# Graph propagation: the first 512 columns of adj^T are loaded first, summed on TensorE and kept on the chip; the first four row tiles of adj are no longer loaded

## The chip, the cores and the metric

The kernel runs on one core of a Trainium2 chip. The metric is the device time of one execution in microseconds (us). The changed part is the first stage of four, the graph propagation (`gcn_propagate`), which takes the first quarter of the time.

## The reference, cut to what matters

With `x` of 4096 tokens by 128 features and `adj` a 4096 x 4096 matrix in float32, the stage computes `x = x + gcn(layernorm(x), adj, W)`:

```python
d_inv_sqrt = jnp.sum(A_tilde, axis=1) ** (-0.5)
A_norm = d_inv_sqrt[:, None] * A_tilde * d_inv_sqrt[None, :]
return jax.nn.relu(A_norm @ H @ W)
```

The row sums of `adj` have to be known before a token can enter the product: token j is scaled by `d_inv_sqrt[j]`. Three further stages (a slice mixer, an attention over the pattern `adj > 0`, a mixture of experts) follow; they use a byte mask of `adj^T > 0` that this stage makes on its way.

## The kernel before

The host hands the kernel `adj` and also `adjT`, its transpose. N = 4096, P = 128, so NT = 32 tiles of 128 tokens; BANK = 512 columns, NB = 8 PSUM banks, GROUP = 4 tiles per bank. The product is accumulated in all eight PSUM banks at once (`gcn_acc`, 128 features x 4096 tokens): tile t adds `y(t)^T @ adjT[tile t, :]`, that is eight matmuls of 128x512, one to a bank (L484; L498 for the last two tiles). In float32 each matmul is two instructions in the trace. `y(t)` is the normalised token tile, scaled by its root of the row sum, with its feature 0 replaced by ones (the weights L447 make up for it). So row 0 of each PSUM bank adds up columns of `adjT`, which are row sums of `adj`, over the tiles done so far.

Where the row sums come from:

- `load_rows(t)` (L333, SyncE) loads the row tile t of `adj` in two or three pieces into a ring of three slots (L338), and ScalarE sums each piece (L361).
- `natural_start(t)` (L244) says from which column on. For the four tiles of group s = 0 it is all 4096 columns. For group s > 0 it is column 512 s - 128 on; the columns before that come out of row 0 of bank s, which is finished first in tile 4s - 2 and which `read_strip(s)` (L393) transposes and copies into `below`.
- `scaled_tokens(t)` (L403, VectorE) adds the parts, ScalarE takes a root (L364), VectorE inverts it and writes `y(t)` (L417, L420) into one of two buffers; from tile 2 on that waits until the product of tile t - 2 is done.

The columns: `load_cols(t)` (L340) loads `adjT` tile t as two halves of 2048 columns, 1 MiB each, into a ring that holds two tiles. A half is loaded anew once TensorE has used it and VectorE has made its mask from it (`keep_mask`, L423, one instruction of 128x2048 a half). `bank_order` puts bank s first in tile 4s - 2 and last in tile 4s - 1.

SyncE issues every transfer of the stage in one order: the slice mixer's small weights (L209), `x` in four quarters (L331), the rows of tile 0, the propagation weights (L348, L349), then for each t the rows of t + 1 and the columns of t. VectorE first prepares the slice mixer's weights (`SliceWeights`, whose words lie in the last four tiles of the mask and whose product goes through bank 0), takes the statistics of all 32 token tiles (L436, L146 to L153), and then runs, for each t, `scaled_tokens(t + 1)` and `keep_mask(t)`. TensorE goes through the tiles in order. In the tail, tiles 30 and 31 are interleaved bank by bank with evacuation (L369), projection by the weights (L471), ReLU (L377) and the addition to `x` (L455).

Of the kernel before, what the change touches and what calls it, by code (L numbers as in the profile page):

```python
# [16 lines left out]
F32 = mybir.dt.float32  # L17
# [9 lines left out]
P = 128  # L27
N = 4096
# [147 lines left out]
class SliceWeights:  # L176
# [5 lines left out]
    def __init__(self, core, st):  # L182
        self.core = core
        words = core.mask[:, NT - 4:NT, :].rearrange("p t n -> p (t n)").bitcast(F32)
# [35 lines left out]
    def multiply(self, pe):  # L220
        nc, acc = self.core.nc, self.core.acc
        pe.wait_ge(self.prepared, 1)
        for h in range(H):
            last = nc.tensor.matmul(acc[:, 0, h * G:(h + 1) * G], self.w_x[:, h, :], self.w_sliceT, start=True, stop=True)
        last.then_inc(self.multiplied, 1)

    def read_products(self, dve, own):
        core, nc, acc = self.core, self.core.nc, self.core.acc
        wc = core.wc[:, :].rearrange("p (h g) -> p h g", h=H)
        products = acc[:, 0, :].rearrange("p (h g) -> p h g", h=H)  # L230
# [28 lines left out]

def bank_order(t):  # L260

    order = list(range(NB))
    if t % GROUP == GROUP - 2 and t < NT - 2:
        s = t // GROUP + 1
        order.sort(key=lambda c: (c // 4 != s // 4, c != s, c))
    if t % GROUP == GROUP - 1 and t < NT - 1:
        s = t // GROUP + 1
        order.sort(key=lambda c: (c // 4 == s // 4, c == s, c))
    return order
# [7 lines left out]
def gcn_propagate(core, st):  # L277
# [3 lines left out]
    adj_cols = core.args["adjT"].rearrange("(t p) (h c) -> t h p c", p=P, h=2)  # L281
# [3 lines left out]
    cols = st.sb("cols", [P, 4, HALF])  # L285
    slices = SliceWeights(core, st)
# [9 lines left out]
    strip = core.mask[0:32, NT - 5, 0:4 * BANK].bitcast(F32)  # L296
    rows_in = [st.sem(f"rows_in{k}") for k in range(SLOTS)]
    cols_in = [st.sem(f"cols_in{k}") for k in range(4)]
    rows_summed = st.sem("rows_summed")
# [21 lines left out]

    with st.block() as block:
# [4 lines left out]
        @block.sync  # L327
        def _(sp):
            slices.load(sp)
            for k in range(4):  # L330
                sp.dma_start(core.x[:, 8 * k:8 * k + 8, :], x_parts[:, 8 * k:8 * k + 8, :]).then_inc(x_in[k], 16)  # L331

            def load_rows(t):  # L333
                for k, (lo, hi) in enumerate(row_pieces(t)):
                    n = FIRST_PIECE[t] + k
                    if n >= SLOTS:
                        sp.wait_ge(rows_summed, n - SLOTS + 1)
                    sp.dma_start(rows[:, n % SLOTS, 0:hi - lo], adj_rows[t][:, lo:hi]).then_inc(rows_in[n % SLOTS], 16)  # L338

            def load_cols(t):  # L340
                for k in range(2):
                    if t >= 2:
                        sp.wait_ge(cols_masked, 2 * (t - 2) + k + 1)
                        sp.wait_ge(cols_used, 2 * (t - 2) + k + 1)
                    sp.dma_start(cols[:, 2 * (t % 2) + k, :], adj_cols[t, bank_order(t)[4 * k] // 4]).then_inc(cols_in[2 * (t % 2) + k], 16)

            load_rows(0)
            sp.dma_start(core.gcn_w[:, :], core.args["L0_gnn_W"]).then_inc(w_in, 16)  # L348
            sp.dma_start(core.gcn_w0[:, :], core.args["L0_gnn_W"][0, :].partition_broadcast(P)).then_inc(w_in, 16)  # L349
            for t in range(NT):  # L350
                if t + 1 < NT:
                    load_rows(t + 1)
                load_cols(t)

        @block.scalar
        def _(act):
            for t in range(NT):
                for k, (lo, hi) in enumerate(row_pieces(t)):
                    n = FIRST_PIECE[t] + k
                    act.wait_ge(rows_in[n % SLOTS], 16 * (n // SLOTS + 1))  # L360
# [29 lines left out]
        def _(dve):  # L390
            own = core.own(dve)

            def read_strip(s):  # L393

                dve.wait_ge(strip_done, s)
# [7 lines left out]
            def scaled_tokens(t):  # L403

                dve.wait_ge(rows_summed, FIRST_PIECE[t + 1])
                s, n = t // GROUP, len(row_pieces(t))
                if t % GROUP == 0 and s:
                    read_strip(s)
                parts = [part_sum[:, t, k:k + 1] for k in range(n)] + ([below[:, t:t + 1]] if s else [])
                total = core.rowsum[:, t:t + 1]  # L410
                if len(parts) == 3:
# [19 lines left out]
            nc.vector.memset(y[:, :, 0:1], 1.0)  # L431
            slices.prepare(dve, own)
            for k in range(4):
                dve.wait_ge(x_in[k], 16)
                for t in range(8 * k, 8 * k + 8):
                    ins = nc.vector.bn_stats(core.stats[:, t, :], core.x[:, t, :])  # L436
                if k == 0:
                    slices.read_products(dve, own)
            own(ins)
            token_statistics(nc, dve, own, core.stats, mean, var_eps)  # L440
            scaled_tokens(0)
            for t in range(NT):
                if t + 1 < NT:
                    scaled_tokens(t + 1)
                if t == 2:
                    dve.wait_ge(w_in, 32)
                    nc.vector.tensor_tensor(core.gcn_w[:, :], core.gcn_w[:, :], core.gcn_w0[:, :], ALU.subtract).then_inc(w_ready, 1)  # L447
                keep_mask(t)
                if t == NT - 2:
# [14 lines left out]
        def _(pe):  # L464
# [8 lines left out]

            pe.wait_ge(slices.read, 1)
            for t in range(whole):
                pe.wait_ge(y_ready, t + 1)
                for k, c in enumerate(bank_order(t)):
                    if k % 4 == 0:
                        pe.wait_ge(cols_in[2 * (t % 2) + k // 4], 16 * (t // 2 + 1))
                    s = t // GROUP + 1  # L480
                    if t % GROUP == GROUP - 1 and c == s:

                        pe.wait_ge(strip_read, s)
                    last = nc.tensor.matmul(acc[:, c, :], y[:, t % 2, :], cols[:, 2 * (t % 2) + k // 4, (c % 4) * BANK:(c % 4 + 1) * BANK],  # L484
                                            start=t == 0, stop=t % GROUP == GROUP - 2 and c == s,
                                            skip_group_check=GROUP * c - 2 < t)
                    if t % GROUP == GROUP - 2 and c == s:
                        last.then_inc(strip_done, 1)
                    if k % 4 == 3:
                        last.then_inc(cols_used, 1)  # L490
            pe.wait_ge(y_ready, NT)
            for k in range(NB + AHEAD + 1):
# [1811 lines left out]
```

## Time and profile before

| | us |
|---|---|
| median of 3 runs | 1123.11 |
| lowest and highest | 1119.97, 1123.44 |
| the profiled execution, its own time | 1120.78 |
| its span in the trace | 1119.0 |
| DMA traffic over the span | 200.80 MB |
| granted TensorE clock, mean | 0.973 |
| TensorE, VectorE, ScalarE busy | 1000.3, 776.4, 583.0 |

The profile shows one execution. Line numbers (L484) are those of the kernel before. PE is TensorE, PEld its weight loads, DVE VectorE, ACT ScalarE, SP SyncE. A row gives the instructions of a group, their busy time, and what ended the idle time of the engine before them. The clock is a share of the full 2.4 GHz. 1.8 us lie between the span and the execution's own time.

### The profile page before, as it was taken

What the parts mean: (1) busy time and instruction counts of PE and PEld (TensorE: products, weight loads), DVE (VectorE), ACT (ScalarE), POOL (GpSimd) and SP (SyncE); (2) the same over time, 40 slices, a digit from 0 to 9 for tenths busy, and PEclk for the clock granted to TensorE, in tenths of its full rate; (3) what the DMA queues carried; (4) which work ended last, traced back from release to release, by engine and by line L of the source; (5) the groups of instructions that cost most, each with busy time, mean ns of one, the idle gap of its engine ahead of it and who ended that gap; (6) DMA issues with size and microseconds to landing.
All of it is one profiled execution on the core that took longest, in us unless ns stands there. A gap on an engine that the chain in (4) does not pass through costs nothing. (4 is left out here: it accounts for less than half of the span.)

```text
span 1119.0 us, 11788 instructions
## 1 busy us (share of the span) xinstructions
PE 1000.3 (89%) x3976; PEld 503.1 (45%) x3980; DVE 776.4 (69%) x1219; ACT 583.0 (52%) x1057; POOL 27.8 (2%) x44
## 2 busy tenths in 40 slices
PE   1787889999789888779999999899999999999997
PEld 1333333444456767524444443344444444445554
DVE  4333344544699664889898999998876599957643
ACT  4444433221589542775555554547656666645564
POOL 0000000000010010100000000000000020000000
PEclk9999999999899898979999999999999999999999
DMA  8999999998343385400000000000000999448784
GB/s 286 418 420 421 419 417 419 419 401 287 120 159 114 136 294 215 160 1 0 1 1 1 1 1 1 0 1 1 0 1 0 340 171 216 132 150 296 278 312 170
DMA packets 75074, 200.80 MB, mean 179 GB/s; under 512 B 7013, under 2 KB 21381, under 8 KB 66566
## 3 DMA queue, kind: packets, MB, share of 16 engines
q1 hardware_dynamic: 69158, 185.63, 43.9%
q0 software_dynamic: 5856, 14.42, 5.9%
q8 instruction: 32, 0.52, 0.2%
q14 instruction: 28, 0.23, 0.1%
HBM read 140.26 MB, written 17.83 MB: 141 GB/s over the span
## 5 line engine op out<-in xcount | busy, mean ns | idle before, releaser
L1766 PE MATMUL late_psum<-att_z,keep_x 128*128 128x512 f32 x1024 | 456.3, 601 | 15.7 <-DVE att_z L1562 11.4
L1533 ACT ACTIVATE att_z<-rows_r_rows,attn_token 128x2048 f32<-128x2048 f32 x127 | 265.8, 2094 | 196.4 <-PE late_psum L1766 196.4
L1562 DVE SCALAR_TENSOR_TENSOR att_z<-att_z,attn_token,masked_mask 128x2048 f32<-128x2048 f32 x127 | 297.1, 2345 | 44.1 <-ACT att_z L1533 42.6
L1766 PEld LDWEIGHTS late_psum<-att_z,keep_x 128*128 128x128 f32 x1024 | 191.8, 191 | 260.9 <-issue 230.5
L484 PE MATMUL gcn_acc<-gcnp_cols,gcnp_y 128*128 128x512 f32 x480 | 215.9, 607 | 43.2 <-DMA gcnp_cols<-in_adjT 41.5
L484 PEld LDWEIGHTS gcn_acc<-gcnp_cols,gcnp_y 128*128 128x128 f32 x480 | 91.2, 194 | 167.3 <-issue 163.1
L361 ACT ACTIVATE gcnp_rows<-gcnp_rows 128x1344 f32<-128x1344 f32 (+7 forms) x56 | 75.8, 1353 | 148.4 <-DMA gcnp_rows<-in_adj 148.0
L427 DVE TENSOR_SCALAR masked_mask<-gcnp_cols 128x2048 uint8<-128x2048 f32 x64 | 77.0, 1221 | 19.7 <-DMA gcnp_cols<-in_adjT 19.6
L1571 DVE TENSOR_SCALAR att_lower<-att_z,attn_token 128x2048 uint8<-128x2048 f32 x64 | 82.2, 1286 | 6.5
L2009 ACT ACTIVATE mlp_hT<-late_psum,masked_mask 128x64 f32<-128x64 f32 x256 | 56.1, 328 | 36.7 <-PE late_psum L2145 36.4
L2054 DVE COPY mlp_rows<-late_psum 128x256 f32<-128x256 f32 x64 | 27.1, 423 | 46.3 <-PE late_psum L2136 36.2
L595 ACT ACTIVATE rows_r_rows<-slig_logits,slig_neg_top 128x64 f32<-128x64 f32 x256 | 54.2, 370 | 6.1 <-DVE slig_neg_top L633 6.1
L412 DVE SCALAR_TENSOR_TENSOR keep_rowsum<-gcnp_part_sum,gcnp_below 128x1 f32<-128x1 f32 x16 | 3.5, 220 | 46.6 <-ACT gcnp_rows L361 46.4
L678 PE MATMUL slig_logits<-keep_wc,rows_r_rows 128*128 128x512 f32 x64 | 32.3, 629 | 3.6 <-ACT rows_r_rows L588 3.6
L686 PE MATMUL slig_gath<-rows_r_rows,slice_sw 128*128 128x128 f32 x256 | 32.9, 284 | 2.0 <-DVE slice_sw L642 2.0
L1729 PE MATMUL late_psum<-att_lower,attn_weigh 128*6 128x512 fp8e4 x256 | 33.1, 379 | 0.0
L1729 PE MATMUL late_psum<-masked_mask,attn_weigh 128*3 128x512 fp8e4 x256 | 33.0, 379 | 0.0
L686 PEld LDWEIGHTS slig_gath<-rows_r_rows,slice_sw 128*128 128x128 f32 x256 | 31.5, 201 | 2.7 <-DVE slice_sw L642 2.7
L2136 PE MATMUL late_psum<-mlp_picked,mlp_hT 128*64 128x256 f32 x240 | 32.5, 392 | 0.0
L2136 PE MATMUL late_psum<-mlp_picked,mlp_h0T 128*64 128x256 f32 x224 | 29.4, 384 | 1.5 <-DMA mlp_picked<-masked_mask 1.5
L2145 PE MATMUL late_psum<-keep_ident,mlp_rows 128*128 128x128 f32 x128 | 26.3, 287 | 4.7 <-DVE mlp_rows L2054 4.7
L1333 PE MATMUL scat_out_ps<-keep_wc,scat_swT 128*128 128x128 f32 x192 | 24.1, 287 | 4.8 <-DMA scat_swT<-swT_scratch 4.8
(328 smaller groups left out, 855.0 us busy)
## 6 DMA issues: line engine op xcount, KB each, us to landing
gcnp_cols<-in_adjT SPq DMA_DIRECT2D x64, 1024.0 KB, 10.5
mlp_picked<-masked_mask SPq DMA_DIRECT2D x60, 512.0 KB, 3.5
masked_mask<-in_L_ffn_WrT SPq DMA_DIRECT2D x2, 4096.0 KB, 19.7
masked_mask<-masked_mask POOLq DMA_DIRECT2D x2, 4096.0 KB, 39.1
gcnp_rows<-in_adj SPq DMA_DIRECT2D x12, 672.0 KB, 8.6
gcnp_rows<-in_adj SPq DMA_DIRECT2D x8, 928.0 KB, 10.3
gcnp_rows<-in_adj SPq DMA_DIRECT2D x8, 800.0 KB, 12.0
scat_swT<-swT_scratch SPq DMA_DIRECT2D x12, 512.0 KB, 4.8
```

Source lines behind the costliest of these rows:

```text
L361: nc.scalar.activation(rows[:, n % SLOTS, 0:hi - lo], rows[:, n % SLOTS, 0:hi - lo], ACT.Copy, accum_out=part_sum[:, t, k:k + 1]).then_inc ...
L427: nc.vector.tensor_scalar(core.mask[:, t, h * HALF:(h + 1) * HALF], cols[:, 2 * (t % 2) + k, :], 0.0, MARK, ALU.is_gt, ALU.mult).then_inc( ...
L484: last = nc.tensor.matmul(acc[:, c, :], y[:, t % 2, :], cols[:, 2 * (t % 2) + k // 4, (c % 4) * BANK:(c % 4 + 1) * BANK], start=t == 0, st ...
L595: ins = nc.scalar.activation(e[:, b, k * G:(k + 1) * G], logits[:, b, k // H, (k % H) * G:(k % H + 1) * G], ACT.Exp, bias=neg_top[:, b, k: ...
L686: nc.tensor.matmul(gath[:, g, :], sw[:, m % 2, at:at + P], xn[:, m, q, :], start=False, stop=False)
L1533: nc.scalar.activation(z[:, n % RING, :], core.r_rows[:, half * HALF:(half + 1) * HALF], ACT.Relu, scale=core.token[:, j, LOW:LOW + 1], bi ...
L1562: nc.vector.scalar_tensor_tensor(out=zn, in0=zn, scalar=core.token[:, j, HIGH:HIGH + 1], in1=core.mask[:, j, half * HALF:(half + 1) * HALF ...
L1571: nc.vector.tensor_scalar(lower[:, at:at + HALF], z[:, n % RING, :], core.token[:, j, MARK_HIGH:MARK_HIGH + 1], MARK, ALU.is_gt, ALU.mult) ...
L1729: last = nc.tensor.matmul(core.psum[at:at + w.shape[1], SUM_BANKS[half][k // 2], :], w, byte.bitcast(F8), start=False, stop=j == NT - 1)
L1766: last = nc.tensor.matmul(core.psum[:, ACC_BANKS[p][half][k], :], core.x[:, j, :], z[:, n % RING, k * BANK:(k + 1) * BANK], start=j == 0, ...
L2009: ins = nc.scalar.activation(hT[l][:, t % 2, k, part], back_ps[:, l, k * P + s * TOK:k * P + (s + 1) * TOK], ACT.Relu, bias=bias[:, l, k, ...
L2136: ins = mm(layer_ps[s * TOK:(s + 1) * TOK, l, 0:HID], h, weights[:, k * HID:(k + 1) * HID], start=k == 0, stop=k == KH - 1)
```

## The change

The row tiles 0 to 3 of `adj` are no longer loaded. In their place SyncE asks, right after the first quarter of `x`, for the columns 0 to 511 of all 32 tiles of `adjT`: seven transfers of four tiles, one of three, and one of the last tile, in pieces of 2 KiB. Tile t's part lies in the first 2 KiB of mask tile t + 1 (the mask isn't written yet), the last one in a buffer of its own. They are kept until tile t has used them, so `load_cols` loads only columns 512 to 4095, in pieces of 2048 and 1536 columns.

The sums of these columns are the whole row sums of tokens 0 to 511. TensorE makes them with a weight matrix whose first column is ones: two matmuls for each of the first seven groups; VectorE adds up the other two tiles of each of these groups (six additions of 128x1024) and TensorE takes that in two matmuls; then four for the last group. The result stands in row 0 of bank 0 and is read by `read_strip(0)`.

The order of SyncE's transfers is new: weights, `x` quarter 0, kept columns, columns of tiles 0 and 1, rows of tile 4, `x` quarters 1 to 3, propagation weights, columns of tile 2, rows of tile 5, then the columns of tile 3 and so on; from tile 5 on the rows of t + 1 and the columns of t, as before. The rows of tile 4 wait for `strip_done`, since the additions and the slice mixer's weights now use the rows' ring. VectorE takes the statistics of token tiles 8 to 31 while tiles 4 to 6 compute. `keep_mask(t)` has three instructions, and waits for the end of tile t - 1, whose kept columns it overwrites.

```diff
 def natural_start(t):
     s = t // GROUP
-    return s * BANK - P if s else 0
+    return s * BANK - P
 def row_pieces(t):
+    if t < GROUP:
+        return []
...
+PIECES = ((1, 5), (5, 8))
+REST = N - BANK
 def bank_order(t):
...
+    parts = [list(range(*PIECES[p])) for p in piece_order(t)]
     if t % GROUP == GROUP - 2 and t < NT - 2:
+        parts[0].sort(key=lambda c: (c != s, c))
+        return parts[0] + [0] + parts[1]
     if t % GROUP == GROUP - 1 and t < NT - 1:
+        parts[1].sort(key=lambda c: (c == s, c))
+    return [0] + parts[0] + parts[1]
...
-    cols = st.sb("cols", [P, 4, HALF])
+    cols = st.sb("cols", [P, 2, REST])
+    first_cols = core.args["adjT"].rearrange("(t p) c -> p t c", p=P)
+    kept_last = st.sb("kept_last", [P, BANK])
+    ones_row = st.sb("ones_row", [P, P])
+    slices = SliceWeights(core, st, row_words[:, 0:PIECE])
+    sums = row_words[:, PIECE:PIECE + 2 * BANK].rearrange("p (k c) -> p k c", k=2)
...
+    def kept(t):
+        return core.mask[:, t + 1, 0:4 * BANK].bitcast(F32) if t < NT - 1 else kept_last[:, :]
+    def kept_pair(t):
+        return core.mask[:, t + 1:t + 3, 0:4 * BANK].bitcast(F32)
...
                     n = FIRST_PIECE[t] + k
+                    if n == 0:
+                        sp.wait_ge(strip_done, 1)
+                        sp.wait_ge(slices.read, 1)
...
-            load_rows(0)
+            load_x(0)
+            for g in range(NT // GROUP):
+                t = GROUP * g
+                n = GROUP if t + GROUP < NT else GROUP - 1
+                if n < GROUP:
+                    sp.wait_ge(slices.prepared, 1)
+                sp.dma_start(core.mask[:, t + 1:t + 1 + n, 0:4 * BANK].bitcast(F32), first_cols[:, t:t + n, 0:BANK]).then_inc(kept_in[g], 16)
+            sp.dma_start(kept_last[:, :], first_cols[:, NT - 1, 0:BANK]).then_inc(kept_in[NT // GROUP - 1], 16)
+            for t in range(2):
+                load_cols(t)
+            load_rows(GROUP)
+            for k in range(1, 4):
+                load_x(k)
...
-            for t in range(NT):
-                if t + 1 < NT:
+            load_cols(2)
+            load_rows(GROUP + 1)
+            for t in range(3, NT):
+                if t > GROUP and t + 1 < NT:
                     load_rows(t + 1)
                 load_cols(t)
...
             def keep_mask(t):
+                if t == NT - 1:
+                    dve.wait_ge(bank_done, 1)
+                elif t:
+                    dve.wait_ge(cols_used, 2 * t)
+                if t:
+                    dve.wait_ge(cols_masked, 2 * t)
+                nc.vector.tensor_scalar(core.mask[:, t, 0:BANK], kept(t), 0.0, MARK, ALU.is_gt, ALU.mult)
...
+            own(nc.vector.tensor_tensor(sums, kept_pair(2), kept_pair(GROUP + 2), ALU.add))
+            for g in range(2, NT // GROUP - 1):
+                dve.wait_ge(kept_in[g], 16)
+                own(nc.vector.tensor_tensor(sums, sums, kept_pair(GROUP * g + 2), ALU.add))
+            dve.sem_inc(kept_summed, 1)
...
+            def sum_columns(columns, start, stop):
+                return nc.tensor.matmul(acc[:, 0, :], ones_row[:, :], columns, start=start, stop=stop)
+            pe.wait_ge(kept_summed, 1)
+            for g in range(NT // GROUP - 1):
+                pe.wait_ge(kept_in[g], 16)
+                for t in (GROUP * g, GROUP * g + 1):
+                    sum_columns(kept(t), t == 0, False)
+            pe.wait_ge(kept_summed, 2)
+            for k in range(2):
+                sum_columns(sums[:, k, :], False, False)
+            pe.wait_ge(kept_in[NT // GROUP - 1], KEPT_LAST)
+            for t in range(NT - GROUP, NT):
+                last = sum_columns(kept(t), False, t == NT - 1)
+            last.then_inc(strip_done, 1)
```

## Rows read from the trace of the kernel before

**Rows 1.** The page: share of each engine and of DMA in 40 slices of 28 us
```profile
PE   1787889999789888779999999899999999999997
DMA  8999999998343385400000000000000999448784
GB/s 286 418 420 421 419 417 419 419 401 287 120 159 114 136 294 215 160 1 0 1 1 1 1 1 1 0 1 1 0 1 0 340 171 216 132 150 296 278 312 170
```
**Rows 2.** Stretches: us, busy of PE, PEld, DVE, ACT, POOL, clock, DMA share, GB/s
```profile
0.00:5.00 5.00, 0.00 (x0) 0.00 (x0) 0.28 (x2) 1.28 (x1) 0.68 (x6) 1.00 0.23 59
5.00:10.00 5.00, 1.95 (x9) 1.96 (x10) 3.46 (x13) 0.00 (x0) 0.00 (x0) 1.00 1.04 283
10.00:15.00 5.00, 1.72 (x9) 1.53 (x8) 3.03 (x8) 0.00 (x0) 0.00 (x0) 1.00 1.12 350
15.00:20.00 5.00, 0.00 (x0) 0.00 (x0) 4.84 (x26) 4.29 (x6) 0.00 (x0) 1.00 1.04 361
20.00:25.00 5.00, 0.00 (x0) 0.00 (x0) 0.91 (x4) 3.80 (x6) 0.00 (x0) 1.00 0.91 294
25.00:30.00 5.00, 0.76 (x1) 0.50 (x2) 1.45 (x4) 2.27 (x5) 0.00 (x0) 1.00 1.01 428
60.00:200.00 140.00, 119.54 (x267) 49.78 (x267) 57.44 (x104) 52.68 (x80) 0.00 (x0) 0.99 1.02 419
220.00:260.00 40.00, 40.00 (x95) 17.75 (x94) 20.20 (x41) 8.76 (x21) 0.00 (x0) 1.00 1.00 390
870.00:890.00 20.00, 20.00 (x54) 9.37 (x53) 12.54 (x6) 14.21 (x10) 0.00 (x0) 1.00 1.05 390
```
**Rows 3.** VectorE in order of time: y of tiles 25, 26 and 31
```profile
229.73 0.35 DVE L420 TENSOR_SCALAR gcnp_y<-keep_x,gcnp_mean,gcnp_scale 128x127 f32<-128x127 f32 x1 [1.83 <-PE gcn_acc L484]
236.59 0.35 DVE L420 TENSOR_SCALAR gcnp_y<-keep_x,gcnp_mean,gcnp_scale 128x127 f32<-128x127 f32 x1 [2.30 <-PE gcn_acc L484]
...
270.93 0.35 DVE L420 TENSOR_SCALAR gcnp_y<-keep_x,gcnp_mean,gcnp_scale 128x127 f32<-128x127 f32 x1 [3.52 <-PE gcn_acc L484]
```
**Rows 4.** VectorE in order of time: second mask half of tiles 2, 10 and 18
```profile
51.77 1.23 DVE L427 TENSOR_SCALAR masked_mask<-gcnp_cols 128x2048 uint8<-128x2048 f32 x1 [1.02 <-DMA gcnp_cols<-in_adjT]
126.09 1.23 DVE L427 TENSOR_SCALAR masked_mask<-gcnp_cols 128x2048 uint8<-128x2048 f32 x1 [1.01 <-DMA gcnp_cols<-in_adjT]
189.98 1.23 DVE L427 TENSOR_SCALAR masked_mask<-gcnp_cols 128x2048 uint8<-128x2048 f32 x1 [1.26 <-DMA gcnp_cols<-in_adjT]
```
**Rows 5.** TensorE's weight loads in tile 0, one before each matmul instruction
```profile
30.23 0.34 PEld L484 LDWEIGHTS gcn_acc<-gcnp_cols,gcnp_y 128*128 128x128 f32 x1 [0.52 <-issue]
31.08 0.34 PEld L484 LDWEIGHTS gcn_acc<-gcnp_cols,gcnp_y 128*128 128x128 f32 x1 [0.52 <-issue]
31.93 0.32 PEld L484 LDWEIGHTS gcn_acc<-gcnp_cols,gcnp_y 128*128 128x128 f32 x1 [0.52 <-issue]
32.49 0.19 PEld L484 LDWEIGHTS gcn_acc<-gcnp_cols,gcnp_y 128*128 128x128 f32 x1 [0.24 <-issue]
32.92 0.19 PEld L484 LDWEIGHTS gcn_acc<-gcnp_cols,gcnp_y 128*128 128x128 f32 x1 [0.24 <-issue]
```
**Rows 6.** VectorE in order of time: the first strip is read, up to y of tile 4
```profile
58.15 0.70 DVE L396 STREAM_TRANSPOSE masked_mask<-gcn_acc 32x512 f32<-32x512 f32 x1 [5.15 <-ACT gcnp_rows L361]
60.55 0.35 DVE L420 TENSOR_SCALAR gcnp_y<-keep_x,gcnp_mean,gcnp_scale 128x127 f32<-128x127 f32 x1
```
**Rows 7.** All engines, 0 to 40 us, by line: statistics and an addition
```profile
L436 DVE BATCH_NORM_STATS2 keep_stats<-keep_x 128x6 f32<-128x128 f32 x32 | 6.4, 277 | 0.2
L215 DVE TENSOR_TENSOR masked_mask<-masked_mask 64x1024 f32<-64x1024 f32 x1 | 1.2, 1217 | 0.0
```
**Rows 8.** The tail in order of time: first evacuation, last mask, first addition
```profile
275.07 0.60 ACT L369 ACTIVATE gcnp_rows<-gcn_acc 128x512 f32<-128x512 f32 x1 [7.82 <-PE gcn_acc L498]
276.04 1.23 DVE L427 TENSOR_SCALAR masked_mask<-gcnp_cols 128x2048 uint8<-128x2048 f32 x1 [1.15 <-DMA gcnp_cols<-in_adjT]
278.92 0.69 DVE L455 TENSOR_TENSOR keep_x<-keep_x,gcnp_rows 128x512 f32<-128x512 f32 x1 [1.65 <-ACT gcnp_rows L377]
```
**Rows 9.** SyncE in order of time: x in four quarters
```profile
3.81 3.99 SPq L331 DMA_DIRECT2D keep_x<-in_x  x4
```
**Rows 10.** DMA, 870 to 890 us: sizes of packets
```profile
DMA packets 3818, 7.80 MB, mean 390 GB/s; under 512 B 16, under 2 KB 16, under 8 KB 3817
```

More of the change, by code:

```diff
@@ L176, with __init__ @@
 class SliceWeights:
-    def __init__(self, core, st):
+    def __init__(self, core, st, words):
         self.core = core
-        words = core.mask[:, NT - 4:NT, :].rearrange("p t n -> p (t n)").bitcast(F32)
         at = 0
@@ L223, in multiply @@
         for h in range(H):
-            last = nc.tensor.matmul(acc[:, 0, h * G:(h + 1) * G], self.w_x[:, h, :], self.w_sliceT, start=True, stop=True)
+            last = nc.tensor.matmul(acc[:, NB - 1, h * G:(h + 1) * G], self.w_x[:, h, :], self.w_sliceT, start=True, stop=True)
         last.then_inc(self.multiplied, 1)
@@ L257, with piece_order @@
 FIRST_PIECE = [sum(len(row_pieces(u)) for u in range(t)) for t in range(NT + 1)]
+def piece_order(t):
+    s = t // GROUP + 1
+    of_s = 0 if s < PIECES[1][0] else 1
+    if t % GROUP == GROUP - 2 and t < NT - 2:
+        return (of_s, 1 - of_s)
+    if t % GROUP == GROUP - 1 and t < NT - 1:
+        return (1 - of_s, of_s)
+    return (0, 1)
 def bank_order(t):
-    order = list(range(NB))
+    s = t // GROUP + 1
+    parts = [list(range(*PIECES[p])) for p in piece_order(t)]
     if t % GROUP == GROUP - 2 and t < NT - 2:
-        s = t // GROUP + 1
-        order.sort(key=lambda c: (c // 4 != s // 4, c != s, c))
+        parts[0].sort(key=lambda c: (c != s, c))
+        return parts[0] + [0] + parts[1]
     if t % GROUP == GROUP - 1 and t < NT - 1:
-        s = t // GROUP + 1
-        order.sort(key=lambda c: (c // 4 == s // 4, c == s, c))
-    return order
+        parts[1].sort(key=lambda c: (c == s, c))
+    return [0] + parts[0] + parts[1]
 TAIL = 2
@@ L295, in gcn_propagate @@
     y = st.sb("y", [P, 2, F])
-    strip = core.mask[0:32, NT - 5, 0:4 * BANK].bitcast(F32)
+    strip = core.mask[0:32, NT - 5, 4 * BANK:8 * BANK].bitcast(F32)
     rows_in = [st.sem(f"rows_in{k}") for k in range(SLOTS)]
     cols_in = [st.sem(f"cols_in{k}") for k in range(4)]
+    w_in = st.sem("w_in")
+    strip_read = st.sem("strip_read")
+    kept_in = x_in[1:4] + rows_in + [w_in, slices.loaded]
+    KEPT_LAST = 16 * (5 + 2)
+    kept_summed = strip_read
     rows_summed = st.sem("rows_summed")
@@ L329, in _, with load_x @@
             slices.load(sp)
-            for k in range(4):
+            def load_x(k):
                 sp.dma_start(core.x[:, 8 * k:8 * k + 8, :], x_parts[:, 8 * k:8 * k + 8, :]).then_inc(x_in[k], 16)
@@ L403, in scaled_tokens @@
             def scaled_tokens(t):
-                dve.wait_ge(rows_summed, FIRST_PIECE[t + 1])
                 s, n = t // GROUP, len(row_pieces(t))
-                if t % GROUP == 0 and s:
+                if s:
+                    dve.wait_ge(rows_summed, FIRST_PIECE[t + 1])
+                if t % GROUP == 0:
                     read_strip(s)
-                parts = [part_sum[:, t, k:k + 1] for k in range(n)] + ([below[:, t:t + 1]] if s else [])
+                parts = [part_sum[:, t, k:k + 1] for k in range(n)] + [below[:, t:t + 1]]
                 total = core.rowsum[:, t:t + 1]
-                if len(parts) == 3:
+                if len(parts) == 1:
+                    own(nc.vector.tensor_copy(total, parts[0]))
+                elif len(parts) == 3:
                     own(nc.vector.scalar_tensor_tensor(out=total, in0=parts[0], scalar=parts[1], in1=parts[2], op0=ALU.add, op1=ALU.add))
@@ L431, in _, with count_tokens, statistics_of @@
             nc.vector.memset(y[:, :, 0:1], 1.0)
+            own(nc.vector.memset(ones_row[:, :], 0.0))
+            nc.vector.memset(ones_row[:, 0:1], 1.0).then_inc(kept_summed, 1)
             slices.prepare(dve, own)
-            for k in range(4):
-                dve.wait_ge(x_in[k], 16)
+            def count_tokens(k):
+                dve.wait_ge(x_in[k], 32 if k else 16)
                 for t in range(8 * k, 8 * k + 8):
                     ins = nc.vector.bn_stats(core.stats[:, t, :], core.x[:, t, :])
[L437 to L440, printed above, removed]
+                return ins
+            def statistics_of(lo, hi):
+                token_statistics(nc, dve, own, core.stats[:, lo:hi, :], mean[:, lo:hi], var_eps[:, lo:hi])
+            own(count_tokens(0))
+            slices.read_products(dve, own)
+            statistics_of(0, 8)
+            for g in range(2):
+                dve.wait_ge(kept_in[g], 16)
+            own(nc.vector.tensor_tensor(sums, kept_pair(2), kept_pair(GROUP + 2), ALU.add))
+            for g in range(2, NT // GROUP - 1):
+                dve.wait_ge(kept_in[g], 16)
+                own(nc.vector.tensor_tensor(sums, sums, kept_pair(GROUP * g + 2), ALU.add))
+            dve.sem_inc(kept_summed, 1)
+            dve.wait_ge(kept_in[NT // GROUP - 1], KEPT_LAST)
             scaled_tokens(0)
@@ L474, in _ @@
+            pe.wait_ge(kept_in[NT // GROUP - 1], KEPT_LAST)
+            for t in range(NT - GROUP, NT):
+                last = sum_columns(kept(t), False, t == NT - 1)
+            last.then_inc(strip_done, 1)
             pe.wait_ge(slices.read, 1)
             for t in range(whole):
+                s = t // GROUP + 1
                 pe.wait_ge(y_ready, t + 1)
[L477 to L480, printed above, removed]
+                for c in bank_order(t):
+                    for k, piece in enumerate(piece_order(t)):
+                        if c in range(*PIECES[piece]):
+                            pe.wait_ge(cols_in[2 * (t % 2) + k], 16 * (t // 2 + 1))
+                    if t == 0 and c == 0:
+                        pe.wait_ge(strip_read, 3)
@@ L486, in _ @@
                                             skip_group_check=GROUP * c - 2 < t)
-                    if t % GROUP == GROUP - 2 and c == s:
+                    if ends_strip:
                         last.then_inc(strip_done, 1)
-                    if k % 4 == 3:
+                    if c in [[b for b in bank_order(t) if b in range(*PIECES[p])][-1] for p in range(2)]:
                         last.then_inc(cols_used, 1)
```

51 lines of the change are left out of this document (29 added, 22 removed).

## The prediction

> **What bounds the kernel now.** I read the 40 slices of the page first. Up to about 250 us the DMA engines are full and move 417 to 421 GB/s, while TensorE is busy for seven to nine tenths [rows 1]. The change touches only that stage, so its limits are all that counts. The stretches say it in numbers: from 60 to 200 us DMA moves 419 GB/s at a share of 1.02, TensorE works 119.5 of 140 us. From 220 to 260 us TensorE works all 40 us, and the rate has fallen to 390 [rows 2]. So the stage has two parts, one bound by bytes and a last one bound by matmuls.
>
> VectorE's order of time shows where one turns into the other. y(25) and y(26) both wait for TensorE, at 229.73 and 236.59, and y(31) follows at 270.93 [rows 3]: 6.86 us a tile, eight matmuls of 0.858. y(31) waits for the end of tile 29, so 270.6 is my mark for before. In the first part the second mask half of a tile starts when its columns land: tiles 2, 10 and 18 at 51.77, 126.09 and 189.98 [rows 4].
>
> Is that landing a plain sum of bytes? SyncE's order puts before the columns of tile t: x and all weights, 2.51 MB; t + 1 column tiles of 2.097 MB; the rows up to tile t + 1. A row tile has 2.097 MB in group 0, then 1.901, 1.638, 1.376, 1.114, 0.852, 0.590, 0.328 (128 rows times 4 bytes times 4096, 3712, 3200, 2688, 2176, 1664, 1152, 640 columns). For tiles 2, 10, 18 that gives 17.19, 48.13 and 74.87 MB, at 0.419 MB/us 41.0, 114.9 and 178.7 us. The landings are 10.7, 11.2 and 11.3 us later [rows 4]. So landing = bytes / 0.419 + 11 holds within 0.3 us over 140 us. The 11 us are the start: in the first 30 us 8.88 MB moved where 12.57 could [rows 2], which is 8.8 us, and some 2.2 us remain for the way to landing.
>
> A tile of group s then asks for 2.097 MB plus one row tile: 7.66 us in group 4, 7.04 in group 5, 6.41 in group 6. It crosses TensorE's 6.86 near tile 22.
>
> **The change, part by part.**
>
> *Bytes.* Row tiles 0 to 3 go: 8.39 MB. The kept columns add nothing to the total; they only come early, 8.39 MB ahead of tile 0, and each column tile shrinks to 1.835 MB. A tile now asks for 1.835 MB plus a row tile: 8.92 us in group 1, 8.29, 7.66, 7.04 (group 4), 6.41 (group 5). The crossing moves forward to tile 18, whose row tile ahead is the last of group 4. Bytes up to the columns of tile 18: 8.39 + 2.51 + 19 x 1.835 + 4 x (1.901 + 1.638 + 1.376 + 1.114) = 69.88 MB. That is 166.8 us, and with the 11.3 of before 178.1. Tile 18 takes bank 5 first, so its last piece is the one of four banks (3.4 us): it ends at 181.5. Tile 29 ends 11 x 6.86 = 75.5 later, at 257.0. Before it was 270.6: **13.6 us less**. It is less than the 20.0 us that 8.39 MB cost, because beyond tile 18 TensorE is the bound, and there the missing columns buy nothing.
>
> *Is the start still 11 us?* Small weights and x quarter 0 come as before (59, then 283 GB/s), to about 6.8 us. Then the kept columns, in packets of 2 KiB. The nearest row is the stretch 870 to 890 us, where nearly all packets lie between 2 and 8 KB with a mean of 2 KB (7.80 MB in 3818) at 390 GB/s [rows 2, 10]. At 390 the 8.39 MB take 21.5 us, and the last of them is moved at 28.3. Against 419 GB/s this start lags by 2.14 MB at 10 us, 0.53 more to the end of the kept columns, 0.75 more for the other three quarters of x in their small packets: 3.42 MB, 8.2 us, where before lost 8.8. The difference of 0.6 I keep back for the thin cover of the next step. Bounds for the kept columns: 419 GB/s (1.5 us better) and the 283 of the 512-byte packets of x (8.1 us worse). I take 390, by size the nearest.
>
> *TensorE before tile 0.* 20 matmuls are added, 17.2 us at the full clock. They lie beside the 21.5 us of loading, all but the last. A group lands every 2.7 us and asks for 1.72, so from its last landing X (28.3 + 2.2 = 30.5) four matmuls and a rest remain, about 3.8 us. Tile 0 of before shows the other price: its first instructions come 0.85 apart, from 32.49 on 0.43 [rows 5], thus 1.2 GHz after a long idle time and then 2.4. At 1.2 GHz a group needs 3.4 of its 2.7 us, so TensorE would be busy without a break, after which the row shows the clock rising; and idle gaps of 1 us stand well below the gaps of some 3 us a tile that the stage has now, where the clock stays at 0.99 [rows 2].
>
> *The first y.* The strip is read as at 58.15 to 60.90, 2.75 us [rows 6]. Tile 0 starts at X + 6.6 = 37.1, later than the 29.2 of before, but TensorE alone would end tile 29 at 37.1 + 30 x 6.86 = 242.9, with 14.1 us to spare against 257.0. So this delay is free unless the queue runs dry.
>
> *Does the queue run dry?* SyncE waits at the rows of tile 4 for the sums (X + 3.8), and x, the weights, the columns of tile 2 and all later issues stand behind it. Cover: the columns of tiles 0 and 1, 3.67 MB, 8.8 us, up to X - 2.2 + 8.8 = X + 6.6; the first new bytes come about X + 5.8. It holds by 0.8 us. Next, rows 4, x and weights fill to X + 17.0; the columns of tile 2 wait for tile 0, X + 13.4 and 2 us more: it holds by 1.6. Rows 5 need a slot, and ScalarE sums rows 4 only after the roots of tiles 1 to 3, about X + 18; in front lie 4.4 us of columns. Nothing else is late.
>
> *Costs at nothing.* Six additions of 128x1024 at 1.22 each and 2.7 us apart [rows 7]. The 24 statistics leave the start and go to tiles 4 to 6, 1.6 to 2.2 us each, plus 1.5 us of small operations; VectorE has 82 of 140 us free there [rows 2]. Without that room y would be late by as much. Nine issues replace eleven on SyncE; at 1 us each like those of x [rows 9] they take 9 us beneath 21.5 of transfer. The new wait of keep_mask for tile t - 1 costs nothing, since y(t + 1) ahead of it waits for the same. In the tail the last mask waits for bank 0 of tile 31 (275.07 before), then 2.5 us of masks end at 277.6, ahead of the first addition at 278.92 [rows 8].
>
> **Sum.** 1120.8 (the profiled execution's own time; the median is 2.3 higher) - 13.6 = 1107.2. I give it as **1107**; a median that stands 2.3 above one execution again would still be well inside the range.
>
> **Rivals.**
>
> *A: the cover of the queue fails.* The summing matmuls run at 1.2 GHz. Then the last six need 10.3 us, the sums are ready at X + 9.0 and not 3.8, the queue stands 4.4 us before the rows of tile 4, and 0.5 more at tile 2. For: the margin is 0.8 us. Against: the clock argument above. 1107.2 + 4.9 = 1112.1.
>
> *B: the small pieces are slow*, at 283 GB/s: 1107.2 + 8.1 = 1115.3. Against: 512-byte packets are four times smaller.
>
> *C, the other side: reading one eighth of each row.* Each partition of such a transfer fetches four pieces that lie 2 MiB apart (128 rows of 16 KiB), which no transfer of the trace does, since rows and columns have one run a partition. If such a pattern halves the 390, the kept columns take 43.0 us, everything in the queue is 21.5 us later: 1128.7, slower than before. It decides from 239 GB/s down (8.39 MB in 21.5 + 13.6 us). For it: nothing in the rows. Against: partitions lie 16 KiB apart as in all loads here. The Trainium skill, DMA: Bandwidth & Descriptors, section Latency and other measured facts, has a rule that would speak against this change: tiles whose partitions lie 2 MiB apart were copied within HBM at 164 GB/s a direction, and at 512 KiB apart at the full 207. If steps within a partition count like steps between them, the rule as a share (0.79 of 390) gives 1113, and as a rate 1137; no run shows it yet.
>
> *D: the whole 20 us come back*, because the last part was held by bytes too (390 GB/s and a share of 1.00 from 220 to 260 us [rows 2]). 1120.8 - 20.0 = 1100.8. Against: y(26) to y(31) wait for TensorE at 6.86 us sharp [rows 3].
>
> *E: no effect*: some other chain paces the stage, 1120.8. Against: the sum of bytes fits within 0.3 us.
>
> **How the numbers follow.** Forecast 0.71, A 0.10, B 0.06, C 0.07, D 0.04, E 0.02. The forecast's own range is 1104 to 1110: 1.5 us each way for the rate and the start, 1.5 for the scatter of the runs (1119.97 to 1123.44). The range of 1102 to 1114 takes in A and half of B and leaves out some 0.17. A measurement of this kernel can tell 0.3%, 3.4 us, from no change. Faster: forecast, A, B and D, 0.91. Same: E, 0.02. Slower: C, 0.07.
>
> **What would show it.** In the profile after: 192.4 MB of traffic; kept columns all landed near 30 us; DMA share near 1.0 from 5 to 170 us with no dent near 37 us (a dent is A); the last sum near 34 us and tile 0 from 37; the mask piece of tile 18 near 178; y(31) near 257.3, 6.86 us a tile from tile 19 on; the rest of the span as long as before. I am wrong if the kept columns land after 33 us (B or C), if tiles after 18 come slower than 6.9 us, or if a later stage changes its length by over 2 us.

## The result, and the profile after

The changed kernel takes **1106.54 us** (median of 4 runs, 1104.75 to 1108.46), the kernel before 1123.28 in the same runs; the ratio is 0.9858 with a 95% interval of 0.983 to 0.9886. The forecast was 1107. The profiled execution has a span of 1103.8 us, against 1119.0.

The page of the changed kernel, the same 40 slices as in [rows 1]:

```profile
PE   6898999999699778589999999899999999999997
DMA  8999999984523567200000000000000999348784
GB/s 319 390 419 419 416 415 401 377 338 165 205 111 111 194 235 272 86 1 1 1 1 0 1 1 1 1 0 1 1 0 5 356 176 225 110 154 309 291 295 173
DMA packets 77587, 192.42 MB, mean 174 GB/s; under 512 B 6965, under 2 KB 21333, under 8 KB 73174
```

The traffic fell from 200.80 to 192.42 MB, the 8.39 that were worked out. The rate is 415 or more from the third slice to the end of the sixth (166 us) and then declines, where in [rows 1] it is 417 or more from the second to the end of the eighth (224 us, and not the "about 250" of the prediction). After the first slice TensorE is busy for eight or nine tenths of the stage.

Stretches of the changed kernel (columns as in [rows 2]):

```profile
0.00:5.00 5.00, 0.00 (x0) 0.00 (x0) 0.48 (x4) 1.28 (x1) 0.68 (x6) 1.00 0.23 61
5.00:10.00 5.00, 2.05 (x10) 2.06 (x10) 3.46 (x13) 0.00 (x0) 0.00 (x0) 1.00 0.98 330
10.00:15.00 5.00, 5.00 (x12) 2.94 (x12) 2.92 (x10) 0.00 (x0) 0.00 (x0) 1.00 1.05 393
15.00:20.00 5.00, 4.93 (x12) 2.02 (x11) 3.75 (x4) 0.00 (x0) 0.00 (x0) 1.00 1.05 387
35.00:40.00 5.00, 3.04 (x7) 1.44 (x8) 3.99 (x13) 0.59 (x2) 0.00 (x0) 1.00 1.01 419
180.00:200.00 20.00, 20.00 (x48) 8.92 (x47) 10.36 (x23) 5.93 (x9) 0.00 (x0) 1.00 1.00 391
```

The kept columns come at 387 to 393 GB/s, as the 2 KiB packets of [rows 10] did at 390. So four pieces of 2 KiB a partition that lie 2 MiB apart, with partitions 16 KiB apart, cost nothing beyond the size of their packets. What the Trainium skill (DMA: Bandwidth & Descriptors, Latency and other measured facts) says of partitions 2 MiB apart did not show for these steps within a partition; its own arrangement was not run here. From 35 to 40 us, where the queue's cover was thin, there is no dent.

VectorE in order of time: the first strip, the first y, the last mask piece of tile 18, and y(31):

```profile
34.17 0.70 DVE L457 STREAM_TRANSPOSE masked_mask<-gcn_acc 32x512 f32<-32x512 f32 x1 [5.97 <-PE gcn_acc L568]
36.51 0.35 DVE L484 TENSOR_SCALAR gcnp_y<-keep_x,gcnp_mean,gcnp_scale 128x127 f32<-128x127 f32 x1
178.00 1.23 DVE L499 TENSOR_SCALAR masked_mask<-gcnp_cols 128x2048 uint8<-128x2048 f32 x1 [0.69 <-DMA gcnp_cols<-in_adjT]
258.37 0.35 DVE L484 TENSOR_SCALAR gcnp_y<-keep_x,gcnp_mean,gcnp_scale 128x127 f32<-128x127 f32 x1 [3.53 <-PE gcn_acc L596]
```

The first three answer to 34.3, 36.8 and 178.1 in the working. y(31) was to come at 257.3 and came at 258.37; before it was 270.93 [rows 3]. So the stage itself gave 12.56 us, not 13.6. Why the last y is late though the last mask of tile 18 is not, TensorE's order of time shows (the last row with a wait for columns; ten products of tiles 17 and 18; banks 1 to 4 of tile 18 and bank 0 of tile 19; ten products as a measure):

```profile
147.94 3.67 PE L596 MATMUL gcn_acc<-gcnp_cols,gcnp_y 128*128 128x512 f32 x8 [1.30 <-DMA gcnp_cols<-in_adjT]
151.45 1.02 PE L596 MATMUL gcn_acc<-masked_mask,gcnp_y 128*128 128x512 f32 x2
...
169.48 8.95 PE L596 MATMUL gcn_acc<-gcnp_cols,gcnp_y 128*128 128x512 f32 x20
...
179.13 3.60 PE L596 MATMUL gcn_acc<-gcnp_cols,gcnp_y 128*128 128x512 f32 x8
182.56 1.02 PE L596 MATMUL gcn_acc<-masked_mask,gcnp_y 128*128 128x512 f32 x2
...
197.15 8.75 PE L596 MATMUL gcn_acc<-gcnp_cols,gcnp_y 128*128 128x512 f32 x20
```

The last wait for columns that has a mark of its own is at 147.94, for the *first* piece of tile 14. In every fourth tile bank s goes first, and even bank 0, whose columns are on the chip, goes behind that piece. So all eight products lie behind 147.94: 147.94 + 16 x 6.86 = 257.7 for the end of tile 29, and it comes at about 258.1. Of the difference 0.2 us lie inside the row at 169.48: the ten products in it take 8.95 us, those at 197.15 take 8.75. That is tile 18's first piece, which lands at about 175.6, just too late; eight products follow and the tile ends at 182.56.

### The profile page after: what moved, and what is told of

It is laid out like the page before. It is cut to its first block and busy times, and to the rows that moved or that the text cites. A ratio compares the mean times of both kernels' runs of the same rounds, so it can differ in the third digit from the quotient of the medians.

```text
span 1103.8 us, 11920 instructions
## 1 busy us (share of the span) xinstructions
PE 1013.2 (92%) x4016; PEld 508.8 (46%) x4020; DVE 787.0 (71%) x1271; ACT 564.2 (51%) x1032; POOL 27.7 (3%) x44
## 2 busy tenths in 40 slices
DMA packets 77587, 192.42 MB, mean 174 GB/s; under 512 B 6965, under 2 KB 21333, under 8 KB 73174
## 5 line engine op out<-in xcount | busy, mean ns | idle before, releaser
L596 PE MATMUL gcn_acc<-gcnp_cols,gcnp_y 128*128 128x512 f32 x420 | 188.4, 598 | 11.3 <-DMA gcnp_cols<-in_adjT 11.3
L596 PEld LDWEIGHTS gcn_acc<-gcnp_cols,gcnp_y 128*128 128x128 f32 x420 | 79.6, 191 | 115.7 <-issue 104.1
L422 ACT ACTIVATE gcnp_rows<-gcnp_rows 128x1856 f32<-128x1856 f32 (+6 forms) x44 | 59.7, 1356 | 105.0 <-DMA gcnp_rows<-in_adj 104.4
L499 DVE TENSOR_SCALAR masked_mask<-gcnp_cols 128x2048 uint8<-128x2048 f32 (+1 forms) x64 | 67.9, 1088 | 6.1 <-DMA gcnp_cols<-in_adjT 5.8
L425 ACT ACTIVATE gcnp_root<-gcnp_var_eps,keep_rowsum 128x1 f32<-128x1 f32 x32 | 9.4, 294 | 74.7 <-DVEq L479 74.7
L484 DVE TENSOR_SCALAR gcnp_y<-keep_x,gcnp_mean,gcnp_scale 128x127 f32<-128x127 f32 x32 | 11.1, 347 | 35.7 <-PE gcn_acc L596 35.1
L596 PE MATMUL gcn_acc<-masked_mask,gcnp_y 128*128 128x512 f32 x60 | 30.7, 593 | 2.9 <-DVE gcnp_y L484 2.9
```

The costliest lines, as they stand in the source:

```text
L499: nc.vector.tensor_scalar(core.mask[:, t, lo:hi], cols[:, t % 2, lo - BANK:hi - BANK], 0.0, MARK, ALU.is_gt, ALU.mult).then_inc(cols_maske ...
L596: last = nc.tensor.matmul(acc[:, c, :], y[:, t % 2, :], columns_of(t, c), start=t == 0 and c > 0, stop=ends_strip, skip_group_check=GROUP ...
```

## The experiments

All are edits of the changed kernel, each with runs of the kernel before beside it. The four runs of one variant lie 2 to 9 us apart, so the reading goes by y(31) in the profile, which marks the end of tile 29 and is untouched by later stages. "Later" and "earlier" are given against both profiles of the changed kernel (258.37 and 259.21). e1 to e4 and e9 to e11 ran on one chip, e5 to e8 on another.

**e5, the changed kernel once more.**

> The changed kernel once more, for the scatter: the runs of the variants so far came from another chip, where y(31) of a variant that should have been equal came 1.35 us later. Expected: y(31) at 258.4 to 259.7, the time 1105 to 1108. If that 1.35 us was the effect of the shorter late rows, y(31) is at 258.4 sharp; if it is scatter, it is nearer 259.7.

1106.23 us (1104.38 to 1109.05), ratio 0.9848 (0.9809 to 0.9886). y(31) at 259.21. The result repeats. y(31) differs by 0.8 us between the two profiles; e2 will show 1.35 us from the same code. So differences below about 1.4 us decide nothing by themselves.

**e1, the bytes put back.** The first 512 columns are loaded a second time with each tile, into free words:

```diff
+                    if k == 0:
+                        at = core.mask[:, t + 1, 4 * BANK:8 * BANK].bitcast(F32) if t + 1 < NT and t + 1 != NT - 5 else again[:, :]
+                        sp.dma_start(at, adj_cols[t][:, 0:again_n if t + 1 == NT or t + 1 == NT - 5 else BANK]).then_inc(cols_in[2 * (t % 2)], 16)
```

> The changed kernel, but with each tile's columns its first 512 are loaded a second time (into mask words that are free), so 7.9 MB of traffic come back while the order, the sums and the early start stay. If the gain is bytes ahead of the crossing: the crossing goes back to tile 22; its first piece lands near 215.5 us and tile 29 ends at 215.5 + 8 x 6.86 = 270.4, against 258.1 measured with the change. That is +12.3 us, and about 1 more because the extra loads come in 2 KiB packets: 1118 to 1119. If the gain came from the new order (rows and x later, first product earlier fed): no loss, 1106.

Measured: 1123.71 us (ratio to before 1.0021, 0.9991 to 1.005): the whole gain is gone. That is 5 us more than the 1118 to 1119 expected. VectorE's y(31), and two stretches:

```profile
273.43 0.35 DVE L489 TENSOR_SCALAR gcnp_y<-keep_x,gcnp_mean,gcnp_scale 128x127 f32<-128x127 f32 x1 [2.89 <-PE gcn_acc L601]
```
```profile
200.00:220.00 20.00, 19.38 (x45) 8.02 (x44) 8.19 (x17) 5.93 (x9) 0.00 (x0) 1.00 1.02 415
220.00:240.00 20.00, 20.00 (x48) 8.84 (x47) 10.29 (x23) 4.65 (x9) 0.00 (x0) 1.00 0.97 377
```

y(31) is 14.2 to 15.1 us later where 13.3 was expected, and the full rate lasts to 220 us again. It is even 2.5 us later than in the kernel before (270.93), so the order of loads, the sums by matmuls and the moved statistics give nothing by themselves. Why the bytes cost 1 to 2 us more than expected was not followed up.

**e2, fewer bytes behind the crossing**, and **e3, fewer bytes ahead of it.** `row_pieces` is cut:

```diff
+    if t >= 5 * GROUP:
+        return [(t * P, t * P + P)]
```
```diff
+    if t < 2 * GROUP:
+        return [(t * P, t * P + P // 2), (t * P + P // 2, t * P + P)]
```

> The changed kernel, but the row tiles 20 to 31 of adj are cut to the 128 columns of their own tokens, 6.3 MB less (the later row sums leave the other columns out). If TensorE bounds the stage from tile 18 on, these bytes are worth nothing: 1105.6 within 1.5, y(31) at 258.4 within 0.3. If bytes bound the last part too, 6.3 MB / 0.419 = 15 us come off: 1091.

> The changed kernel, but the row tiles 4 to 7 are cut to the 128 columns of their own tokens, 7.3 MB less and early (these row sums leave the other columns out). 7.3 MB / 0.419 = 17.5 us at most. TensorE alone allows 15.3 (37.0 + 30 x 6.86 = 242.8 against 258.1). But the two column buffers don't let the queue run ahead: columns 8 can't be asked for before tile 6 has used its buffer near 85 us, so I expect about 10 us (8 to 13): 1095.6. If TensorE bounded the whole stage: nothing.

Both leave out part of the row sums, so their output is wrong and only their times are used.

e2: 1107.68 us, y(31) at 259.72, within 0.5 us of e5 but outside the 258.4 +- 0.3 expected. The lateness is there before the edit acts: tile 14 waits at 149.31, 1.37 us later than in the changed kernel, and from that wait to y(31) it takes 110.41 us, against 110.43 (147.94 to 258.37). So 6.3 MB less give nothing, and rival D is dead. The row of tile 14, and a stretch that shows the room, TensorE full and DMA at 0.69:

```profile
149.31 3.67 PE L598 MATMUL gcn_acc<-gcnp_cols,gcnp_y 128*128 128x512 f32 x8 [1.26 <-DMA gcnp_cols<-in_adjT]
```
```profile
180.00:200.00 20.00, 20.00 (x48) 8.93 (x47) 10.10 (x24) 2.09 (x9) 0.00 (x0) 1.00 0.69 247
```

e3: 1102.94 us (1101.81 to 1103.69), y(31) at 253.41: 5.0 to 5.8 us earlier, of 17.5 that the bytes are worth, and not the 10 expected. Where the rest went, its stretches show:

```profile
50.00:55.00 5.00, 5.00 (x13) 2.19 (x12) 2.24 (x4) 0.00 (x0) 0.00 (x0) 1.00 0.31 67
60.00:80.00 20.00, 20.00 (x48) 8.79 (x47) 12.05 (x34) 2.06 (x11) 0.00 (x0) 1.00 0.80 290
80.00:100.00 20.00, 19.79 (x47) 8.61 (x46) 13.00 (x36) 8.37 (x11) 0.00 (x0) 1.00 1.02 418
```

At 50 to 55 us, and for a fifth of the time from 60 to 80, the queue had nothing to do: TensorE worked without a break and held both column buffers. Between 30 and 140 us this variant moved 39.9 MB, the changed kernel 45.2 (sums of the stretches). It needed 7.3 MB less and moved 5.3 less: it is 2.0 MB ahead, 4.9 us. By the shares of its stretches, 8.0 us were idle, which at 0.419 MB/us is 3.4 of the 5.3 MB. The rest went as slower transfer, in part an effect of the edit itself: 64 columns of a row are packets of 256 bytes, and from 50 to 55 us a share of 0.31 moved 67 GB/s, half of what that share moves at 419 GB/s for all. Bytes that are spared where TensorE is the bound for the moment are lost in good part to idle transfer engines, and the stage is bound by bytes again later.

**e4, all sums on TensorE.** The six additions go; four matmuls a group instead of two:

```diff
-            own(nc.vector.tensor_tensor(sums, kept_pair(2), kept_pair(GROUP + 2), ALU.add))
...
-                for t in (GROUP * g, GROUP * g + 1):
+                for t in range(GROUP * g, GROUP * g + GROUP):
```

> The changed kernel, but TensorE sums all 32 kept tiles, VectorE none. 32 matmuls from 11.5 us on, the first four microseconds at 1.2 GHz: the sums end near 40.8 us instead of 33.9. If the queue's cover is what counts, rows 4 come 6.9 us later, less the 0.8 of cover: a dent in DMA between 37 and 43 us and the end +6: 1111.6. If only TensorE's 14 us of spare time counts, the delay is free: 1105.6.

1113.6 us (1110.09 to 1117.38; 1111.6 was expected), y(31) at 264.97, 5.8 to 6.6 us later; the first y is 6.6 us later. TensorE's 14 us of spare time did not save it, the dry queue decides:

```profile
35.00:40.00 5.00, 5.00 (x13) 2.17 (x12) 0.00 (x0) 0.00 (x0) 0.00 (x0) 1.00 0.49 202
40.00:45.00 5.00, 2.10 (x6) 0.77 (x5) 3.12 (x13) 0.59 (x2) 0.00 (x0) 1.00 0.66 218
```

The dent is 4.25 us (0.51 x 5 + 0.34 x 5), so the cover had 2.3 us to spare, not 0.8; another part goes at 50 to 55 us (share 0.92), where the columns of tile 2 wait.

**e6, the same dent without touching an engine.** Only SyncE's order is changed:

```diff
-            for t in range(2):
-                load_cols(t)
+            load_cols(0)
             load_rows(GROUP)
+            load_cols(1)
```

> The changed kernel, but the rows of tile 4 stand in SyncE's order ahead of the columns of tile 1, so behind the kept columns only tile 0's 4.4 us of transfer cover the wait for the sums; no byte and no product is changed. By my working the queue runs dry for 3.6 us; by the spare cover that the variant with all sums on TensorE showed (6.6 us later sums, 4.3 us of idle DMA) for 2.1. The end moves by as much: +2.1 to +3.6 on y(31) against the changed kernel of the same call. If only TensorE's spare time counts: 0.

1111.81 us (1108.15 to 1114.35), y(31) at 261.79, 2.6 us after e5. The stretch 30 to 35 us has a DMA share of 0.60, 2 us of idle time:

```profile
30.00:35.00 5.00, 4.08 (x10) 1.52 (x8) 0.70 (x1) 0.00 (x0) 0.00 (x0) 1.00 0.60 247
```

The 2.1 to 3.6 us expected are met. An idle microsecond of the queue at the start comes back at the end, though the first y stands at 36.53 as in e5 (36.61).

**e9, fewer products in the last part.** Bank 5 is left out of tiles 20 to 29 (the output is wrong, only the time is used):

```diff
                 for c in bank_order(t):
+                    if c == 5 and t >= 20:
+                        continue
```

> The changed kernel, but bank 5 is left out of tiles 20 to 29 (ten of the matmuls of 128x512; the output of tokens 2560 to 3071 lacks those tiles). All transfers stay. If TensorE bounds the last part, 10 x 0.858 = 8.6 us come off y(31): 249.8 to 250.6. By the sum of bytes the columns would allow that (tile 29 not before 246.5). If bytes bound the last part: nothing, 258.4 to 259.2.

1100.35 us (1096.21 to 1102.48), y(31) at 252.48: 5.9 to 6.7 us earlier, not 8.6. TensorE was the bound, as e2 says too, but with a product less a tile it meets the transfers four times, of which two rows:

```profile
202.47 1.95 PE L598 MATMUL gcn_acc<-gcnp_cols,gcnp_y 128*128 128x512 f32 x4 [0.51 <-DMA gcnp_cols<-in_adjT]
215.74 5.42 PE L598 MATMUL gcn_acc<-gcnp_cols,gcnp_y 128*128 128x512 f32 x12 [0.16 <-DMA gcnp_cols<-in_adjT]
```

So the two bounds lie close together behind the crossing.

**e10, bank 0 first.** The chain read from the trace suggests it:

```diff
-        return parts[0] + [0] + parts[1]
+        return [0] + parts[0] + parts[1]
```

> The changed kernel, but in tiles 2, 6, 10 and so on bank 0, whose columns are on the chip already, goes ahead of the first piece instead of behind it. The end is set by the first piece of tile 14 (147.94 us, then eight products without a break to the end), so one product, 0.86 us, moves out of that chain: y(31) at 257.5 to 258.4. If the chain of the row sums (the strip comes one product later) sets the end instead: the same or 0.9 later.

y(31) at 257.79, 0.6 to 1.4 us earlier. That is within the 257.5 to 258.4 expected and within its scatter, so the gain is not shown; the time, 1109.77 (1104.48 to 1113.67), can't tell it either. Tile 14 now waits at 147.79 with seven products behind it instead of eight:

```profile
147.79 6.28 PE L596 MATMUL gcn_acc<-gcnp_cols,gcnp_y 128*128 128x512 f32 x14 [0.55 <-DMA gcnp_cols<-in_adjT]
```

**e7, e8 and e11, an earlier start and a later x.** e7 asks for the first kept group ahead of the small weights; e8 adds e10 and takes the last quarter of x behind the crossing; e11 is e7 with e10.

```diff
+            load_kept(0)
             slices.load(sp)
...
-            for g in range(NT // GROUP):
+            for g in range(1, NT // GROUP):
```
```diff
-            for k in range(1, 4):
+            for k in range(1, 3):
...
                 load_cols(t)
+                if t == NT - 12:
+                    load_x(3)
...
+                if t == NT - 10:
+                    own(count_tokens(3))
+                    statistics_of(24, NT)
```

> The changed kernel, but the first kept group is asked for ahead of the slice mixer's five small weight loads. The queue has work 2.5 to 3 us earlier; bytes bound the stage to tile 18, so y(31) comes 2.4 us earlier (2 to 3). If the start is TensorE's or the strip's affair: the first y comes earlier, but y(31) stays.

> As the one before, and two more edits that the same sum of bytes suggests: the last quarter of x is loaded and counted at tiles 20 to 22, behind the crossing (0.52 MB in 512-byte packets, 1.75 us less ahead of it), and in every fourth tile bank 0, whose columns are on the chip already, goes ahead of the first piece instead of behind it (0.86 us, since the first piece of tile 14 or 18 sets the end). Expected y(31): 2.4 + 1.75 + 0.86 = 5.0 us earlier than the changed kernel, the time 1100.6. If TensorE or the strips take over as the bound: 2.4 or less.

> The variant with the first kept group ahead of the slice mixer's weights, and bank 0 ahead of the first piece, without the late quarter of x that cost a new wait at tiles 20 to 23. The first gave 0.44 us, the second should give 0.86: y(31) 1.3 us earlier than the changed kernel, about 257.5. Rival: the two don't add, since the spare time of the strips is used up: 258.4.

e7: 1106.59 us, y(31) at 258.77, 0.4 us before e5 and not 2.4, so within the scatter. The first 5 us moved 177 GB/s instead of 60, but the next 5 only 269 instead of 327, and the slice mixer's weights arrived 2.5 us later, so that TensorE began its sums 2.5 us later and the first y came at 36.64, no earlier than before the edit:

```profile
0.00:5.00 5.00, 0.00 (x0) 0.00 (x0) 0.48 (x4) 1.28 (x1) 0.68 (x6) 1.00 0.61 177
5.00:10.00 5.00, 0.00 (x0) 0.00 (x0) 1.23 (x2) 0.00 (x0) 0.00 (x0) 1.00 1.18 269
```

At 10 us it is 0.3 MB ahead, 0.7 us. Why the small packets cost more in this order was not tried.

e8: 1107.95 us (1100.6 was expected), y(31) at 259.07, nothing gained where 5.0 us were expected. Up to y(17) it was ahead by 1.8 us (161.15 against 162.95 in e5). Then the late quarter of x stands in the queue before the rows of tile 22 and the columns of tile 21: ScalarE waits 6.91 us for the rows, and TensorE stops for the columns, behind bank 0 of tile 21. (y(22) comes only at 197.73, but nothing waits for it: tile 22 starts at 203.86.)

```profile
195.23 1.59 ACT L429 ACTIVATE gcnp_rows<-gcnp_rows 128x1664 f32<-128x1664 f32 x1 [6.91 <-DMA gcnp_rows<-in_adj]
197.75 6.28 PE L606 MATMUL gcn_acc<-gcnp_cols,gcnp_y 128*128 128x512 f32 x14 [1.33 <-DMA gcnp_cols<-in_adjT]
```

At tiles 19 to 22 a tile asks for 6.41 us of transfer in 6.86 of products: only 0.45 us a tile of room, and 1.75 us put there at once don't fit. e11, which has e8's other two edits without the late quarter, is 1.2 us earlier (below); that is again within the scatter, so the cause rests on the rows above.

e11: 1104.92 us (1100.23 to 1107.15), ratio 0.9848 (0.9806 to 0.9889), y(31) at 257.89, between the 257.5 expected and its rival's 258.4. That is the lowest median of the variants that compute the whole result, but its interval and that of the changed kernel (0.9858) cover each other; it is not shown to be faster.

## Why the prediction was right

- **What bounds the stage.** Right. e1 puts the bytes back and the gain is gone; e2 and e9 show that TensorE, not bytes, sets the part behind the crossing. In all seven profiles with the changed kernel's order of banks and all its products (e2 to e7 and its own) y(31) follows the wait of tile 14 by 110.3 to 110.5 us, wherever that wait falls.
- **The sum of bytes.** Right: 178.1 for the last piece of tile 18, measured 178.00.
- **The gain of 13.6 us in the stage.** 12.56 in the profile, and 11.7 by e5. The step that was mis-sized is "it ends at 181.5": it counted four products behind the last piece of tile 18. The trace shows the whole tile behind the first piece, in tile 14 (147.94 + 6.86) as in tile 18, which ended at 182.56. Working from the last piece missed some 1 us. By first pieces the same sum comes out: tile 18's last piece lands at 178.1, its first 2.5 us ahead (2048 columns, 1.05 MB), and 175.6 + 12 x 6.86 = 257.9 for the end of tile 29. For tile 14 the bytes are 58.09 MB, so 149.9 for the last piece (measured 149.74), 148.0 for the first, and 257.8.
- **The start.** The kept columns came at 390 as taken from [rows 2, 10], so B and C fell (and E, no effect, falls with the interval of 0.983 to 0.9886). The sums of groups 4 to 6 took 1.98 us of every 2.7 and left 0.7 idle, as at the full clock (one row below), and the sums ended at 33.9, so A fell; the cover held with 2.3 us to spare instead of 0.8 (e4). The statement that a later first y is free "unless the queue runs dry" holds, but the condition is what counts: of e4's 6.6 us of delay, TensorE's 14.1 us of spare time absorbed some 0.8 at most, no more than the scatter.

```profile
24.23 1.98 PE L568 MATMUL gcn_acc<-masked_mask,gcnp_ones_row 128*128 128x512 f32 x4 [0.74 <-DMA masked_mask<-in_adjT]
```

- **The clock argument against A.** Its end came true, one premise did not hold. The gaps before were 0.6 to 3.2 us, most of them 1.2 or 1.8 and not "some 3 us a tile", and the 0.99 is a mean from 60 to 200 us in which the stretch 60 to 80 us has 0.91. The changed kernel too has 0.94 from 100 to 120 us, where the products behind a gap of 2.11 us took 5.37 us instead of the 3.67 behind the gap at 147.94. That cost the end nothing: in e5 the same products took 3.67 us (at 118.16), and its y(31) is no earlier.
- **Costs at nothing.** Right: after the first y, TensorE has no wait for VectorE up to 258 us, in spite of the additions, the statistics and the third mask instruction; the second mask piece of tile 31 was done before the first addition of the tail.
- **The rest of the span.** It was to be as long as before, and the prediction named a change by over 2 us as a sign of being wrong. In the two profiles this sign came true: the spans differ by 15.2 us, y(31) by 12.56, and behind y(31) lie 848.1 us before and 845.4 after, with the same instructions from the second stage on. But e5, the same kernel, again has 848.1, as before the change. In the variants this part took 840.5 (e11) to 848.6 us (e6), so 2.7 us lie within its scatter, and the profiles show no effect of the change here. The mean granted clock alone doesn't explain that scatter: e11 has 0.978, but e9 with 844.0 us has 0.972, as e6 has. The medians leave it open: they gained 16.7 us, and 16.5 in e5's runs, 4 to 5 us more than the stage gave in the profile.
- **The number.** It came out better than its parts, by luck. The sum starts from 1120.8, one execution; from the median of the same runs, 1123.28, less 13.6 it would be 1109.7, 3.1 us above the 1106.54 measured. A start 2.5 us too low, 1 us too much in the stage (2 by e5) and some 4 us that no term of the sum has nearly cancel.

## What to carry to other kernels

Where a transfer-bound part hands over to an engine-bound one, a byte saved is worth its time only up to the crossing; find the crossing as a sum of bytes against a sum of products, and count from the wait that is last to end with no gap behind it, here the first piece of a tile and not the last. Ahead of the crossing the idle time of the queue came back at the end (2.0 us as 2.6 in e6), though the engine had 14 us to spare, so a new wait on the issuing engine needs transfers queued in front of it that last longer than it does. And a load moved behind the crossing has to fit into the room that the steps there leave: in e8 it did not.

## What the runs showed that was not expected

- Buffers limit what fewer bytes can give: with 7.3 MB less early (e3), DMA had a share of 0.31 at 50 to 55 us and 0.80 at 60 to 80, and only 5.0 to 5.8 us of 17.5 came off; a part of the loss is that of smaller packets.
- An earlier first request gave the queue 2.0 us more of busy time in the first 10 us but only 0.3 MB (e7): up to 10 us 277 GB/s over the busy time (2.23 MB in 8.05 us), where the changed kernel had 323 (1.96 MB in 6.05 us, 0.23 x 5 + 0.98 x 5).
- The part behind y(31) varies by 8 us between profiles of kernels whose later stages are identical, more than the effects of most single edits here; only a mark inside the stage can tell them.
